# Two sixteen-head attention stages: scores computed twice in 32-row tiles in one pipeline of head pairs, instead of turned probabilities in turns by batch

## The edit

The class that served both stages is replaced. Queries, keys and values lie in 32 rows a head, four heads a 128-row chunk. For a pair of heads PE makes the scores with queries on the partitions and adds the mask by a product with an identity matrix; DVE takes the maximum of each row for both heads in one instruction per token tile and writes it beside the queries (layer 2 splits it into a high and a low part in bf16); PE turns those rows again, and three steps later makes the scores once more with keys on the partitions, the maximum taken off by the product itself, and adds the turned mask; ACT takes the exponential of both heads in one instruction, straight into the operand of the value products. The value products of four heads write four groups of 32 partitions of one bank; the sum of the exponentials comes from columns of ones in the values. Results are copied by ACT, turned by PE and divided by DVE. The scores of layer 0 are fp32 products of 16 and 17 rows, those of layer 2 bf16 products of 17 and 19. The loop over batches and its barriers are replaced by one unrolled pipeline of 64 pairs, with the projections of a batch at fixed steps before its first pair and its output projection after. Of the diff the core is shown; the copies, the projections and the code removed from the class are left out.

```diff
-class Attention:
...
+class TurnedAttention:
...
+    H, D, HP, G = 16, 16, 32, 4
+    CHUNKS, PAIRS = H // G, H // 2
+    LAG = 3
...
+        self.first, self.second = (self.D + 1, self.D + 3) if rounded else (self.D, self.D + 1)
+        self.q_rows = [s.sb(f"q_rows{i}", [P, 2, self.H, self.HP], self.dt) for i in range(2)]
+        self.k_rows = s.sb("k_rows", [P, 2, self.H, self.HP], self.dt)
+        self.v_rows = [s.sb(f"v_rows{i}", [P, 2, self.H, self.HP]) for i in range(3)]
+        self.qT, self.qmT = (s.sb(n, [P, self.CHUNKS, SEQ], self.dt) for n in ("qT", "qmT"))
+        self.kT = [s.sb(f"kT{i}", [P, self.CHUNKS, SEQ], self.dt) for i in range(2)]
...
+        self.psS, self.psM = s.ps("scores", [P, 2, BANK]), s.ps("scores_turned", [P, 2, BANK])
+        self.psO = s.ps("pv", [P, BANK])
...
+    def reach(self, h):
+        return SEQ if self.rounded or h < 4 else 3 * P // 2
+    def skip(self, h):
+        return 0 if self.rounded or h < 4 else P // 2
...
+    def flip_again(self, nc, pe, n, bank, ident):
+        b, c = divmod(n, self.CHUNKS)
+        if self.rounded:
+            pe.wait_ge(self.max_split, n + 1)
+        else:
+            pe.wait_ge(self.max_taken, self.G * (n + 1))
+        for t in range(2):
+            src = self.q_rows[b % 2][:, t, c * self.G:(c + 1) * self.G, :].rearrange("p h d -> p (h d)")
+            ins = nc.tensor.transpose(bank[:, t * P:(t + 1) * P], src, ident[:])
+        ins.then_inc(self.again_turned, 1)
...
+    def scores(self, nc, pe, p, r, C):
+        if p is not None:
+            b, c, first = self.place(p)
+            half = c * self.halves // self.CHUNKS
+            pe.wait_ge(self.queries_kept, b * self.halves + half + 1)
+            pe.wait_ge(self.keys_kept, b * self.halves + half + 1)
+        if r is not None:
+            rb, rc, rfirst = self.place(r)
+            pe.wait_ge(self.again_kept, r // 2 + 1)
+            if r:
+                pe.wait_ge(self.exp_done, r)
+        for j in range(2):
+            if p is not None and p:
+                pe.wait_ge(self.max_taken, 2 * p)
+            for t in range(2):
+                if p is not None:
+                    at = slice((first + j) % self.G * self.HP, (first + j) % self.G * self.HP + self.first)
+                    lo = self.skip(first + j) if t else 0
+                    ins = nc.tensor.matmul(self.psS[:, j, t * P + lo:P + 2 * t * P], self.qT[at, c, t * P:(t + 1) * P],
+                                           self.kT[b % 2][at, c, lo:(t + 1) * P], start=(t == 0), stop=False,
+                                           skip_group_check=True)
+                if r is not None:
+                    at = slice((rfirst + j) % self.G * self.HP, (rfirst + j) % self.G * self.HP + self.second)
+                    reach = self.reach(rfirst + j)
+                    to, tokens = (slice(reach, reach + P), slice(P, SEQ)) if t else (slice(0, reach), slice(0, reach))
+                    nc.tensor.matmul(self.psM[:, j, to], self.kT[rb % 2][at, rc, t * P:(t + 1) * P],
+                                     self.qmT[at, rc, tokens], start=(t == 0), stop=False, skip_group_check=True)
+        if p is not None:
+            for j in range(2):
+                h = first + j
+                if self.skip(h):
+                    to = [(slice(0, P), slice(0, P)), (slice(P + self.skip(h), CAUSAL3), slice(P + self.skip(h), CAUSAL3))]
+                    for at, of in to:
+                        ins = nc.tensor.matmul(self.psS[:, j, at], C["ident_bf"][:], C["window"][:, of], start=False, stop=True,
+                                               skip_group_check=True)
                 else:
+                    ins = nc.tensor.matmul(self.diagonal(self.psS, j), C["minus_ident_bf" if self.rounded else "ident_bf"][:],
+                                           spread(C["causal"][:, 0:P], 1, [P, 2, P]), start=False, stop=True,
+                                           skip_group_check=True)
+                ins.then_inc(self.scores_done, 1)
+        if r is not None:
+            for j in range(2):
+                if self.reach(rfirst + j) == SEQ:
+                    ins = nc.tensor.matmul(self.diagonal(self.psM, j), C["minus_ident_bf" if self.rounded else "ident_bf"][:],
+                                           spread(C["causal_turned"][:], 1, [P, 2, P]), start=False, stop=True,
+                                           skip_group_check=True)
+                else:
+                    ins = nc.tensor.matmul(self.psM[:, j, 0:self.reach(rfirst + j) + P], C["ident_bf"][:],
+                                           C["window_turned"][:], start=False, stop=True, skip_group_check=True)
+            ins.then_inc(self.less_max, 1)
...
+    def maxima(self, nc, dve, link, p, C):
+        b, c, first = self.place(p)
+        if self.rounded:
+            dve.wait_ge(self.scores_done, 2 * p + 2)
+            for t, (lo, hi) in enumerate(((0, P), (P, CAUSAL3))):
+                ins = nc.vector.tensor_reduce(self.peak[:, t, first:first + 2], self.psS[:, :, lo:hi], AX_X, ALU.max)
+            if p % 2 == 0:
+                ins.then_inc(self.max_taken, 2)
+                return
+            ins.then_inc(self.max_taken, 2)
+            dve.wait_ge(self.max_taken, 2 * p + 2)
+            hs = slice(c * self.G, (c + 1) * self.G)
+            high, low = (self.q_rows[b % 2][:, :, hs, self.D + i] for i in (1, 2))
+            link(nc.vector.tensor_copy(high, self.peak[:, :, hs]))
+            nc.vector.tensor_tensor(low, self.peak[:, :, hs], high, ALU.subtract).then_inc(self.max_split, 1)
+        else:
+            dve.wait_ge(self.scores_done, 2 * p + 2)
+            for t, (lo, hi) in enumerate(((0, P), (P + self.skip(first), CAUSAL3))):
+                ins = nc.vector.tensor_reduce(self.q_rows[b % 2][:, t, first:first + 2, self.D], self.psS[:, :, lo:hi],
+                                              AX_X, ALU.min)
+            ins.then_inc(self.max_taken, 2)
+    def exponentials(self, nc, act, r):
+        b, c, first = self.place(r)
+        n, j = r // 2, r % 2 * 2
+        act.wait_ge(self.less_max, r + 1)
+        if n >= 2:
+            act.wait_ge(self.pv_done, n - 1)
+        width = self.reach(first) + P
+        nc.scalar.activation(self.probsT[:, n % 2, j:j + 2, 0:width], self.psM[:, :, 0:width], ACT.Exp,
+                             scale=1.0 / self.D ** 0.5 if self.rounded else -1.0).then_inc(self.exp_done, 1)
...
+    def values(self, nc, pe, n):
+        b, c = divmod(n, self.CHUNKS)
+        pe.wait_ge(self.exp_done, 2 * n + 2)
+        if c == 0:
+            pe.wait_ge(self.v_ready, 2 * (b + 1))
+        if n:
+            pe.wait_ge(self.o_kept, n)
         for t in range(2):
+            for j in range(self.G):
+                h = c * self.G + j
+                reach = self.reach(h)
+                out = self.psO[j * self.HP:(j + 1) * self.HP, P:SEQ] if t else self.psO[j * self.HP:(j + 1) * self.HP, 0:reach]
+                probs = self.probsT[:, n % 2, j, reach:reach + P] if t else self.probsT[:, n % 2, j, 0:reach]
+                ins = nc.tensor.matmul(out, self.v_rows[b % 3][:, t, h, :], probs, start=(t == 0), stop=(t == 1),
+                                       skip_group_check=True)
+        ins.then_inc(self.pv_done, 1)
+    def keep_values(self, nc, act, n):
+        act.wait_ge(self.pv_done, n + 1)
+        if n >= 2:
+            act.wait_ge(self.o_turned, n // 2)
+        nc.scalar.copy(self.oU[:, n % 2, :], self.psO[:, 0:SEQ]).then_inc(self.o_kept, 1)
...
+        PAIRS, N, LAG = att.PAIRS, BATCH * att.PAIRS, att.LAG
+        STATS, APPLY, TURN_X, QUERIES, VALUES_KEYS = -10, -9, -8, -7, (-6, -5)
+        BY_POSITION_Q, BY_POSITION_K = (-5, -4), (-3, -2)
+        FLIP_Q, FLIP_K = ((-2,), (-1,)) if rounded else ((-2, 0), (-1, 2))
+        NORMALISE, TURN_O, OUT = (9, 13), 14, 21
+        FIRST, LAST = STATS, N + PAIRS
...
+            @block.tensor
+            def _(pe):
+                ring = Ring(psA, readers)
+                for step in range(FIRST, LAST + 1):
+                    p = step if 0 <= step < N else None
+                    r = step - LAG if 0 <= step - LAG < N else None
+                    att.scores(nc, pe, p, r, C)
+                    if (n := chunk_due(step, AGAIN)) is not None:
+                        att.flip_again(nc, pe, n, view(ring.claim(pe)), ident)
...
-        turn((0, 0), None, None)
-        turn((2, 1), 0, None)
-        with nc.Fori(0, BATCH - 2) as b:
-            turn((b * 2 + 4, b + 2), b * 2 + 2, b * 2)
-        turn(None, 2 * (BATCH - 1), 2 * (BATCH - 2))
-        turn(None, None, 2 * (BATCH - 1))
```

More of the change, by code:

```diff
@@ L429, in normalise, with turn_rows @@
         ins.then_inc(self.o_ready, 1)
+    def turn_rows(self, nc, pe, b, bank, ident):
+        pe.wait_ge(self.o_ready, 2 * (b + 1))
+        for k in range(2):
+            for t in range(2):
+                ins = nc.tensor.transpose(bank[:, k * SEQ + t * P:k * SEQ + (t + 1) * P],
```

(140 more changed lines are left out.)

725 lines of the change are left out of this document (314 added, 411 removed).

## What the kernel has to compute

```
h = layernorm(x);  q = h Wq + bq;  k, v = ctx Wk + bk, ctx Wv + bv
layer 0 (fp32):  q, k turned by position (rotary);  heads 0-3 causal, heads 4-15 causal within a window of 63 keys
layer 2 (bf16):  scores scaled by 1/4, causal, and keys masked by mask_if1
p = softmax(q k^T + mask);  x = x + (p v) Wo + bo
```

## The kernel as it stood

| what | value |
|---|---|
| time, median of 3 runs | 2637.33 us (2635.78 to 2638.02) |
| the profiled execution | 2634.2 us, span 2632.4 us |
| PE busy | 1969.1 us, 75% |
| PE weight loads | 1621.9 us, 62% |
| DVE busy | 1599.5 us, 61% |
| ACT busy | 1253.7 us, 48% |
| POOL busy | 651.5 us, 25% |
| TensorE clock granted, mean | 0.872 of full |
| layer 0's first context load starts | 33.87 us |
| last addition to x in layer 0's attention | 342.79 us |
| first probabilities turned, last sum of layer 2's attention | within 950 to 1232.4 us |

### Its profile

One profiled execution on the slowest core, in us unless ns is written; L12 is line 12 of the kernel. 1 busy time (PEld: TensorE's weight loads), 2 busy tenths in 40 slices (PEclk: granted clock), 3 DMA queues, 4 the chain that ended last, 5 costly groups with the idle time before them and its releaser, 6 DMA issues. The chain is left out here.

```text
span 2632.4 us, 39353 instructions
## 1 busy us (share of the span) xinstructions
PE 1969.1 (75%) x12782; PEld 1621.9 (62%) x12782; DVE 1599.5 (61%) x4614; ACT 1253.7 (48%) x2784; POOL 651.5 (25%) x518
## 2 busy tenths in 40 slices
PE   3999948884654448995688769767886968669997
PEld 2887847783442226664455547645655756569997
DVE  3777655563567755555576745467765532478886
ACT  1666714561114437664465533356553323246764
POOL 1000003773540010000333301053320111125653
PEclk9999967897876769897799979889997989779999
DMA  2000015784100010000000000100000011357774
GB/s 82 9 4 8 4 49 160 190 195 110 40 20 0 0 32 9 8 8 35 36 1 1 1 35 0 37 1 1 1 1 34 0 39 32 118 170 229 215 226 94
DMA packets 51249, 147.29 MB, mean 56 GB/s; under 512 B 10520, under 2 KB 25248, under 8 KB 47008
## 3 DMA queue, kind: packets, MB, share of 16 engines
q1 hardware_dynamic: 33440, 121.35, 13.5%
q0 software_dynamic: 17664, 24.13, 5.4%
HBM read 124.48 MB, written 20.97 MB: 55 GB/s over the span
## 5 line engine op out<-in xcount | busy, mean ns | idle before, releaser
L381 ACT ACTIVATE x_probs<-x_masked,x_negmax 128x128 f32<-128x128 f32 (+1 forms) x512 | 204.1, 449 | 37.8 <-DVE x_negmax L401 37.2
L1650 PE MATMUL f_bank<-f_x_high,f_weights_high 128*128 128x256 f32 x690 | 206.0, 299 | 10.2 <-DVE f_weights_low L1773 5.5
L1773 DVE TENSOR_TENSOR f_weights_low<-f_weights_raw,f_weights_high 128x1024 fp32r<-128x1024 f32 (+2 forms) x115 | 171.3, 1491 | 69.2 <-ACT f_weights_high L1692 68.5
L1650 PE MATMUL f_bank<-f_x_low,f_weights_high 128*128 128x256 f32 x690 | 201.7, 292 | 0.0
L1650 PE MATMUL f_bank<-f_x_high,f_weights_low 128*128 128x256 f32 x690 | 201.0, 291 | 0.0
L525 ACT ACTIVATE a_probs<-a_masked,a_negmax 128x128 f32<-128x128 f32 (+1 forms) x256 | 113.4, 444 | 121.7 <-DVE a_negmax L513 121.7
L1541 POOL DMA_INDIRECT f_rows_got<-rows,f_source x92 | 136.7, 1485 | 128.5 <-DVE f_target L1857 86.5
L375 ACT COPY x_probsT<-x_probs_turned 128x384 f32<-128x384 f32 x256 | 121.3, 474 | 79.1 <-PE x_probs_turned L348 77.0
L401 DVE CUSTOM_DVE_ANT_0 x_masked<-x_scores,all_causal 128x128 f32<-128x128 f32 x320 | 100.3, 354 | 79.9 <-PE x_scores L334 55.0
L1692 ACT CAST f_weights_high<-f_weights_raw 128x1024 fp32r<-128x1024 f32 (+2 forms) x115 | 145.2, 1264 | 6.5 <-DMA f_weights_raw<-in_L_experts 5.4
L348 PE MATMUL x_probs_turned<-all_ident,x_probs 128*128 128x128 f32 x768 | 140.5, 294 | 7.9 <-ACT x_probs L381 7.9
(11 more groups left out here) (447 smaller groups left out, 6035.9 us busy)
## 6 DMA issues: line engine op xcount, KB each, us to landing
f_weights_raw<-in_L_experts SPq DMA_DIRECT2D x23, 1408.0 KB, 6.5
f_weights_raw<-in_L_experts SPq DMA_DIRECT2D x23, 768.0 KB, 5.8
f_weights_raw<-in_L_experts SPq DMA_DIRECT2D x23, 514.0 KB, 3.8
f_weights_raw<-in_L_experts SPq DMA_DIRECT2D x23, 512.0 KB, 5.1
x_ctxT<-in_ctxT SPq DMA_DIRECT2D x36, 256.0 KB, 2.7
f_wqkv<-in_L_wqkv SPq DMA_DIRECT2D x3, 1536.0 KB, 6.4
rows<-f_ln_out SPq DMA_DIRECT2D x8, 512.0 KB, 2.7
w_ffn_weights<-in_L_ffn SPq DMA_DIRECT2D x4, 768.0 KB, 4.4
```

What stands on the lines that cost most here:

```text
L381: ins = nc.scalar.activation(self.prow[:, step % 2, a:b], self.masked[:, step % 2, a:b], ACT.Exp, scale=-1.0, bias=self.negmax[:, t, step: ...
L1650: ins = nc.tensor.matmul(bank[:, f % 2 * BLOCK:(f % 2 + 1) * BLOCK], a[b % 2][:, at:at + P], m[:, b % 2, k, :], start=(k == 0 and i == 0), ...
L1773: nc.vector.tensor_tensor(wL[b % 2][:, columns], raw[b % 2][:, columns], wH[b % 2][:, columns].bitcast(F32), ALU.subtract).then_inc(sem["w ...
```

## Timing with the edit

Run time went down by 4.2%.

The changed kernel takes 2523.14 us (median of 4 runs, 2523.04 to 2528.54) against 2636.73 us: a ratio of 0.958, 95% interval 0.956 to 0.959, 113.6 us less. The profiled execution spans 2521.2 us. The stages show where this comes from.

| stage | before, us | after, us | difference | forecast |
|---|---|---|---|---|
| layer 0 attention | 326.3 | 295.4 | -30.9 | -64 |
| layer 2 attention | 286.5 | 198.3 | -88.3 | -80 |

The account below looks back on a forecast made before the run. PE's work, with its wait for the maxima, was taken to bound both attention stages: batches of 27 us against 35 in layer 0 and 21 against 31 in layer 2, 144 us less in all; forecast 2490 us, range 2435 to 2565.

Parts of the forecast that it names:

- PE's chain sets the pace: Inside a turn of both attention stages, PE's scores, three turned tiles and three value products a head bound it, 32 of 35 us busy.
- the difference of 35 and 27 us: Layer 0 attention: a batch was taken as 35 us before the change and 27 us after, eight steps of 3.4 us.
- Its sum of 144 us less: Both attention stages over eight batches: 8 x 8 us saved in layer 0 plus 8 x 10 us in layer 2.
- the feared way to a slower kernel: Layer 0: 32-row fp32 matmuls don't overlap, adding 1.3 us a step; 40 us a batch, near 2650 us; chance of slower 0.05.
- one scores bank a head makes PE wait for the maxima: Both attention stages: this wait raises PE's 3.2 us a pair to 3.4 us a step in layer 0; layer 2 takes 2.6.
- the 27 forecast: Layer 0 attention after the change: a batch of eight steps at 3.4 us each takes 27 us.
- The 2.6 us a pair taken for layer 2: Layer 2 attention after the change: a step takes 2.6 us and a batch of eight steps 21, against 31 before.
- Filling and draining replace the first and last turns about evenly: Ends of both attention stages: the long pipeline's 18 steps beyond the 64 cost about what the old first and last turns did.

## Looking back

### Why the prediction was right in its outcome and wrong on layer 0

It forecast 2490 us in a range of 2435 to 2565; the kernel takes 2523.14. Direction and range came out, and layer 2 gained 88 us where 80 were forecast, but the whole gain is 113.6 us and not 147, and layer 0 gained 30.9 us where 64 were forecast.

The main cause of the gain is that PE, the busiest engine of both stages, gets through a batch sooner. The lines below go from a stage's first maximum to its last; PE's busy time stands behind the length, and the granted clock is the third number from the end. For layer 0 they are the kernel before, the changed kernel, the changed kernel with DVE's addition to x moved ahead in its step, and the changed kernel drained between batches (12 steps a batch); for layer 2, before and changed:

```profile
61.80:332.20 270.40, 250.11 (x1823) 220.27 (x1822) 192.21 (x869) 186.64 (x456) 16.37 (x28) 1.00 0.02 6
...
50.30:297.40 247.10, 218.84 (x2254) 153.44 (x2253) 128.88 (x413) 85.36 (x164) 14.66 (x18) 0.91 0.02 7
...
51.50:274.70 223.20, 203.70 (x2255) 142.01 (x2253) 128.71 (x413) 85.13 (x164) 14.66 (x18) 0.98 0.03 7
...
49.90:316.20 266.30, 238.49 (x2247) 168.31 (x2246) 131.52 (x420) 84.64 (x162) 15.36 (x21) 0.88 0.02 6
...
975.60:1221.80 246.20, 222.63 (x1626) 168.05 (x1627) 142.54 (x736) 172.91 (x415) 9.82 (x19) 0.90 0.02 7
...
944.80:1104.90 160.10, 126.29 (x1574) 72.71 (x1572) 110.05 (x334) 107.74 (x204) 11.11 (x18) 0.86 0.03 9
```

In layer 0 the stretch fell from 270.4 to 223.2 us once the wait for a bank was out of the way, and PE's idle time in it stayed at 20 us: what went was busy time. In layer 2 busy time fell by 96 us and the stretch by 86. Two things can be in this, and no run parts them cleanly.

One is less work for PE. In layer 0, by the starts of PE's timeline, two light heads before the change took 150.94 - 148.48 = 2.46 us; of a pair now, scores and masks take 1.34, and half of the two tiles turned again, half of the value products of four heads and a share of the turned results 0.11, 0.43 and 0.11, together 2.0:

```profile
148.48 0.30 PE L332 MATMUL x_scores<-x_kT,x_qT 128*128 128x128 f32 x1
...
150.94 0.31 PE L332 MATMUL x_scores<-x_kT,x_qT 128*128 128x128 f32 x1
```

```profile
96.83 0.86 PE L368 MATMUL x_pv<-x_probsT,x_v_rows 128*32 128x256 f32 x16
97.89 0.34 PE L285 MATMUL x_scores<-x_kT,x_qT 16*128 16x128 f32 x1 [0.21 <-ACT x_probsT L351]
...
99.23 0.38 PE L256 MATMUL x_work<-all_ident,x_q_rows 128*128 128x128 f32 x2
99.45 0.60 PE L228 MATMUL x_work<-all_ident,x_q_rows 128*128 128x128 f32 x4
```

That is 3.7 us a batch. Queries and keys are turned in 16 tiles a batch instead of 32, at 0.11 us each 1.8 us less, and the 1.5 us are gone that PE idled between one batch's last scores and the next one's first (1.24 at the barrier, 0.22 behind it). This estimate comes to 7.0 us a batch, and the batch fell from 36.6 to 29.6 us once the bank wait was removed.

The other is that batches overlap. Before, 10.6 us in layer 0 and 8.4 in layer 2 passed between the last head of a batch and the first of the next, 8.8 and 6.9 us more than a head's step. With the new kernel drained between batches again, its work unchanged and the projections beside the scores, layer 2 took 40.0 us more than the changed kernel, and layer 0 43.0 us more than with the same kernel relieved of its bank wait. But those 83 us are what the overlap is worth to the new kernel, not what the old seams cost: the drained kernel ran layer 0 at a granted clock of 0.88 where the kernel before had 1.00, and its seams leave sets of score products alone (0.75 us for one set, against 0.78 for two that overlap). The barrier itself is a small part: put back without a drain, nine in each layer cost 0.9 us apiece. In layer 2 the drained kernel is still 48.2 us shorter than the kernel before, 50.7 of them between first and last maximum and 4.7 in the fill, against 7.1 lost at the end: there cheaper heads and fewer barriers are worth about as much as the drain costs. In layer 0 the share of each stays open; the estimate above leaves little for the seam beyond PE's idle 1.5 us.

Against both stands a new wait in layer 0, of PE for a PSUM bank that DVE frees late. With DVE's addition moved ahead the stage took 22.8 us less, and this wait is the main cause of layer 0's shortfall.

Step by step:

- "PE's chain sets the pace": so it did inside a turn. The prediction gave the seams no price of their own; its sum held their gain in the difference of 35 and 27 us. It took a batch before for 35 and 31 us; the trace has 36.6 and 31.1. Its sum of 144 us less gives 2493 us, and it forecast 2490.
- ACT: an exponential of two heads estimated at 1.0 us takes 0.70 to 0.81. DVE: two heads estimated at 1.1 us take 0.97 (0.42 + 0.55) in window heads, 1.02 to 1.10 in causal ones. The first was too high, the second right, and neither set the pace of layer 0.
- Scores in four row groups estimated at 1.0 to 1.2 us a pair: 0.78. Masks estimated at 0.45: 0.56. The score products of layer 0 start at 100.61 us and the mask products at 101.39:

```profile
100.61 0.34 PE L285 MATMUL x_scores<-x_kT,x_qT 16*128 16x128 f32 x1
...
101.39 0.45 PE L300 MATMUL x_scores<-all_window,all_ident_bf 128*128 128x128 bf16 x4
```

  Each fp32 product stands as two records, two passes; the products of a pair are worth 20 passes of 128 columns, and in the kernel before one such pass took 0.11 us (two in 0.22, by the starts of these lines of PE's timeline before), 2.2 us in a row:

```profile
174.59 0.39 PE L361 MATMUL x_pv<-x_v_rows,x_probsT 128*128 128x128 f32 x2
...
174.81 0.39 PE L362 MATMUL x_pv<-x_v_rows,x_probsT 128*128 128x128 f32 x2
```

  So the products overlap 2.8 times, also with fp32's two passes each, and the feared way to a slower kernel did not come. The Trainium skill, "TensorE: Matmul & The Clock Gate", section "Measured speedup vs the span model", has a measured speedup of 3.07 times for four row tiles of 512 columns; the trace agrees in kind, with 2.8 for its mix of 128 and 192 columns.
- The step that failed: 3.4 us a pair in layer 0, set by "one scores bank a head makes PE wait for the maxima". A steady batch takes 34.3 us, 4.3 a pair. In one of its eight steps PE stood idle for 2.91 us until DVE's addition of the last output projection freed one of three work banks, and then ran at half clock (granted clock 0.50): four turned tiles took 1.12 us against 0.66. With that addition alone moved ahead in DVE's step PE idled 0.65 us there, the batch took 29.6 us, the stage 22.8 us less and the kernel 2498.3 us. Of the batch's 7.3 us above the 27 forecast, the bank explains 4.7; 2.6 us, 0.3 a pair, stay as a plain under-estimate.
- The maxima were not the wait. With the maxima taken for the first token tile only, 0.42 us a pair in place of about 1.0, layer 2 got only 3.4 us shorter; there a light step ends with ACT, whose exponentials and copy of the turned queries stand ahead of PE's next scores. The 2.6 us a pair taken for layer 2 was near the 2.56 measured (20.5 us a batch), for another reason than given.
- "Filling and draining replace the first and last turns about evenly": the fill got 18 us shorter in the two stages together (13.1 and 4.9) and the tails 8.3 longer (5.6 and 2.7), so that some 10 us were gained where none were forecast.

Over 35 us of layer 0 the granted clock was 0.90 of full, against 1.00 before the change and 1.00 with the wait removed; its two levels are 2.4 and 1.2 GHz, and right behind the idle 2.91 us it was at the lower. The Trainium skill, in the same page's section "What's actually happening", says that the clock is set by how busy PE has been recently. The trace agrees: the clock stood at 1.00 ahead of the idle stretch and at 0.50 behind it.

### What to carry to other kernels

Price the seam of a batched pipeline by itself, and by what the busiest engine does in it, not by its length: here 10.6 us passed between the last head of a batch and the next batch's first, and PE was idle for 1.5 of them. A drained copy of a new kernel prices the overlap for the new kernel; look at its clock before reading it as the price of the old seams. When stages share a small ring of PSUM banks, look in every step for the reader that frees the bank claimed next and put it first in its engine's step, since here the engine that waited bounded the stage and paid again at a lower clock. And judge an experiment by the stage that it should have changed, as two of these landed at their forecast time though the split between the layers was not the one expected.

### What the runs showed of the hardware

Adding eighteen barriers of all engines to a running pipeline cost 0.9 us each. At an old one DVE stood idle for 4.5 us, most of it while PE finished the last heads; PE itself stood idle for 1.2. With batches 14 steps apart and projections alone in the gaps, layer 0 ran at a granted clock of 0.60 to 0.83 for long stretches though PE was counted busy 29 to 33 of 35 us, and the layer took 94.6 us more. With 12 steps and the projections beside the scores the clock was 0.88 and the layer 20.1 us longer; two things were changed at once there. Eight score records of one set alone took 0.75 us, sixteen of two sets in four row groups 0.78.
